# Ten inverse roots of a gated mixture-of-experts kernel moved from VectorE to GpSimd

## The chip, the core and the metric

The kernel runs on one core of a Trainium2 chip. The metric is the device time of one launch in microseconds (us). Engines are named as the profile names them: PE is TensorE, PEld its weight load, DVE is VectorE, ACT is ScalarE, POOL is GpSimd, and SP is the engine that issues most of the transfers. The queue of an engine is worked off in order: an instruction that waits holds back all that is written behind it.

## What is computed

`x` and `ctx` are 4096 tokens of 128 features, in 64 sequences of 64. In short:

```python
def reference(x, ctx, g_xattn, g_ffn, shared_w1, shared_w2, experts_w1, experts_w2, gate_w):
    q = layernorm(x)
    x = x + tanh(g_xattn) * (q + tril(ctx @ ctx.T) @ q)       # per sequence
    n = layernorm(x)
    shared = silu(n @ shared_w1.T) @ shared_w2.T
    top_gates, top_idx = top_k(n @ gate_w.T, 2)               # 2 of 8 experts
    gates = scatter(softmax(top_gates), top_idx)
    selected = sum_e gates[:, e] * (silu(n @ experts_w1[e].T) @ experts_w2[e].T)
    return x + tanh(g_ffn) * (shared + selected)

def layernorm(x):
    return (x - mean(x)) / sqrt(var(x) + 1e-5)
```

There are two layer norms, each over all 4096 tokens. The kernel does them in 8 groups, so there are 16 norms of one group.

## The kernel before

**Tiles and stages.** A tile is 128 tokens on the 128 partitions, a group is four tiles, and there are 8 groups (0 to 7). In the first stage, some 86 us long, each group passes through attention, the second norm, the gate, and the choice of two experts; the shared expert's matmuls fill the gaps of PE. The row of each token (its normalised features and what the gate chose) is written to a table in device memory, `x_dram`, sorted by expert: that is `scatter_x`, one indirect transfer for each tile and choice. In the second stage 71 blocks of 128 rows are loaded back from that table (`load_x`, by SP), transposed on PE (`transpose_rows`), sent through their expert (`up`, `down`), scaled, and written by `scatter_y` to `y_dram`. In the end the rows come back in token order and are added up.

**The norms.** `mean_variance` leaves the mean and the variance of a group in `mv`, on DVE. What follows is of two sorts. For the first norm of groups 0 to 3 and the second norm of groups 0 and 1, DVE's `for_power` writes minus the mean and the variance plus epsilon, and POOL's `norm` raises the latter to the power -0.5 (L448) and multiplies (L449). The other ten norms are done on DVE by `norms`, in three runs: an integer guess and three Newton steps, 13 short instructions in a row (L684 to L691), for four norms in the first run (first and second norm of groups 2 to 5, as far as due: first norms 4 and 5, second norms 2 and 3), four in the second (first norms 6 and 7, second norms 4 and 5) and two in the third (second norms 6 and 7). ACT's `centre_and_scale` (first norm, tile `q`, L551) and `normalise` (second norm, tile `n`, L561) wait for the result.

**The order.** All of it is written out by hand. DVE's loop over `s` runs `choose(s)` (the gate's two best and a running count, `tally`), `residual` (the attention's sum and the statistics of the second norm), `place(s)` (the row numbers, `slot`) and `statistics1`; at odd `s` the Newton run stood between `residual(s + 2)` and `choose(s)`. PE's `positions(s)` (L992) waits for the tally of `choose(s)`.

**POOL's queue.** After its constants POOL writes the rows: for groups 0 to 3 both choices of each tile, 32 transfers, that is stage 0 of the table; then the first choices of groups 4 to 7, 16 transfers, stage 1; then, in turn with the first sixteen `scatter_y`, their second choices, 16 transfers, stage 2. After every second transfer of groups 0 to 6, `pause` clears a spare tile (`spacer`, L500).

**SP's queue.** SP waits for all of stage 0 (`x_scattered[0]`) before it loads the blocks of the sets 0 to 2 (2, 4 and 4 blocks), for stage 1 before set 5, and for stage 2 before set 9 (blocks 34 to 37). PE transposes a set six blocks before it is used, in its own queue between the matmuls, so a set that has not landed stops PE:

```python
if sets[set_from[b] + X_SETS][0] == FULL:
    sp.wait_ge(padded_out, 16 * (E + 1))
    sp.wait_ge(x_scattered[2], 16 * STAGE_TILES[2])
load_x(set_from[b] + X_SETS)
```

Of the kernel before, what the change touches and what calls it, by code (L numbers as in the profile page):

```python
# [5 lines left out]
def flamingo_gated_moe(nc, xP, ctxT, g_both, sw1T, sw2T, w1T, w2T, gateT, outP):  # L6
    f32 = mybir.dt.float32
    bf16 = mybir.dt.bfloat16
    i32 = mybir.dt.int32
    u32 = mybir.dt.uint32  # L10
    ALU = mybir.AluOpType
# [4 lines left out]
    P = 128  # L16
# [9 lines left out]
    G = 4  # L26
    GROUPS = TILES // G
    GW = G * D
    EPS = 1e-5
# [81 lines left out]
    with stack:  # L111
        def sb(name, shape, dt=f32):
            return stack.enter_context(nc.sbuf_tensor(name, shape, dt))

        def sem(name):
            return stack.enter_context(nc.semaphore(name))
# [34 lines left out]
        rstd = sb("rstd", [P, GROUPS + 3, 2, G])  # L151
        shift = sb("shift", [P, GROUPS + 3, 2, G])
        neg_mean = sb("neg_mean", [P, GROUPS + 3, 2, G])
        half_bits = sb("half_bits", [P, 2, 2, G], i32)
        square = sb("square", [P, 2, 2, G])
        minus_half = sb("minus_half", [P, G])
        warm = sb("warm", [P, 512], bf16)
        spacer = sb("spacer", [P, 400])
# [81 lines left out]
        stats2_done = sem("stats2_done")  # L240
        rstd2_done = sem("rstd2_done")
        shift2_done = sem("shift2_done")
        pairs_done = sem("pairs_done")
        n_done = sem("n_done")
        nT_psum = sem("nT_psum")
        nT_done = sem("nT_done")
# [59 lines left out]
        def in_range(g):  # L306
            return 0 <= g < GROUPS
# [3 lines left out]
        def first(g):  # L311
            return g, 1

        def second(g):
            return g + 2, 0
# [108 lines left out]
        def _(pool):  # L424
# [52 lines left out]
            def block_constants():  # L477
                chained(pool.iota(block_start[:, :], pattern=[[P, USED]], base=0, channel_multiplier=0,
                                  allow_small_or_imprecise_dtypes=True))
                chained(pool.memset(ones_s[:, :], 1.0))  # L480
                chained(pool.memset(expert_step[:, :], 1.0))
                chained(pool.memset(expert_step[:, :].rearrange("p (i e) -> p i e", e=E)[:, :, E - 1], float(1 - E)))
                chained(pool.memset(expert_step[:, SEGMENTS - 1:], 0.0))
                chained(pool.memset(starts[:, SEGMENTS:], float(E * REGION)))
                chained(pool.memset(capped[:, 0:1], 0.0))
                chained(pool.memset(pad[:, :, :], 0.0))
                chained(pool.memset(pad[:, :, AT:AT + RANKED], -1.0))
                chained(pool.iota(pad[:, :, ID], pattern=[[P, PADS]], base=K * T, channel_multiplier=1,
                                  allow_small_or_imprecise_dtypes=True))
                pool.memset(unused[:, 0:1], 0.0).then_inc(consts_ready, 1)  # L490
# [16 lines left out]
            norm2(1)  # L507
            norm1(3)
            block_constants()
            for g in range(GROUPS):  # L510
                pool.wait_ge(slots_done, g + 1)
                for i, (t, k) in enumerate([(t, k) for t in range(G) for k in range(K if g < GB else 1)]):
                    scatter_x(g, t, k)
                    if i % 2 == 1 and g < GROUPS - 1:
                        pause()
            later = [(g, t) for g in range(GB, GROUPS) for t in range(G)]

# [18 lines left out]
        def _(act):  # L536
# [5 lines left out]

            def centre_and_scale(g):
                slot, kind = first(g)
                if g < GROUPS // 2:
                    act.wait_ge(shift1_done, g + 1)
                else:
                    act.wait_ge(pairs_done, g // 2 - 1)
                at_least(act, attn_psum, g - 1)
                for t in range(G):  # L550
                    act.activation(q[:, g % 2, t * D:(t + 1) * D], xres[:, tile(g, t)], ACT.Identity,  # L551
                                   bias=shift[:, slot, kind, t:t + 1], scale=rstd[:, slot, kind, t:t + 1]).then_inc(q_done, 1)

            def normalise(g):
                slot, kind = second(g)
                if g < 2:
                    act.wait_ge(shift2_done, g + 1)
                else:
                    act.wait_ge(pairs_done, g // 2)
                for t in range(G):  # L560
                    act.activation(n[:, g * G + t, 0:D], xres[:, tile(g, t)], ACT.Identity,  # L561
                                   bias=shift[:, slot, kind, t:t + 1], scale=rstd[:, slot, kind, t:t + 1]).then_inc(n_done, 1)
# [90 lines left out]
        def _(dve):  # L653
            step = [0]

            def chained(instruction):
                step[0] += 1
                instruction.then_inc(route, 1)
                dve.wait_ge(route, step[0])

            def mean_variance(g, slot_kind, which, part_done):
                slot, kind = slot_kind
                for t in range(G):
                    dve.bn_stats(stats[:, which, g % 2, t, :], xres[:, tile(g, t)]).then_inc(part_done, 1)  # L664
                dve.wait_ge(part_done, G * (2 * g + 1))
                for t in range(G):
                    dve.bn_aggr(mv[:, slot, kind, t, :], stats[:, which, g % 2, t, :]).then_inc(part_done, 1)
                dve.wait_ge(part_done, G * (2 * g + 2))
# [6 lines left out]
            def statistics1(g):  # L675
                dve.wait_ge(x_in[load_of[g]], 16)
                mean_variance(g, first(g), 0, stats1_part)

            def norms(slots, kinds):
                out, var = rstd[:, slots, kinds], var_eps[:, slots, kinds]
                bits, sq = half_bits[:, :, kinds], square[:, :, kinds]
                chained(dve.tensor_scalar(var, mv[:, slots, kinds, :, 1], EPS, None, ALU.add))  # L684
                chained(dve.tensor_scalar(bits, var.bitcast(i32), 1, None, ALU.logical_shift_right))
                chained(dve.tensor_scalar(out.bitcast(i32), bits, -1.0, float(0x5f3759df), ALU.mult, ALU.add))
                for _ in range(3):
                    chained(dve.tensor_tensor(sq, out, out, ALU.mult))
                    chained(dve.scalar_tensor_tensor(out=sq, in0=sq, scalar=-0.5, in1=var, op0=ALU.mult, op1=ALU.mult))
                    chained(dve.scalar_tensor_tensor(out=out, in0=sq, scalar=1.5, in1=out, op0=ALU.add, op1=ALU.mult))  # L690
                return dve.scalar_tensor_tensor(out=shift[:, slots, kinds], in0=mv[:, slots, kinds, :, 0], scalar=-1.0,  # L691
                                                in1=out, op0=ALU.mult, op1=ALU.mult)

            def mask_scores(g):
                if g == 0:
# [7 lines left out]
            def residual(g):  # L703
                if g == 0:
                    dve.wait_ge(tanh_done, 1)
                dve.wait_ge(attn_psum, g + 1)
                dve.scalar_tensor_tensor(out=xres[:, group(g)], in0=ps_q[:, :], scalar=tanh_g[:, 0:1],  # L707
                                         in1=xres[:, group(g)], op0=ALU.mult, op1=ALU.add).then_inc(x1_done, 1)
                dve.wait_ge(x1_done, g + 1)
                mean_variance(g, second(g), 1, stats2_part)  # L710

            def add_shared(g):
                dve.wait_ge(shared_out, g + 1)
# [136 lines left out]
            chained(dve.memset(restart[:, :, 0:1], 0.0))  # L850
            chained(dve.memset(so_far[:, :, G:], 0.0))
            statistics1(0)
            for_power(first(0)).then_inc(stats1_done, 1)
            statistics1(1)
            for_power(first(1)).then_inc(stats1_done, 1)
            mask_scores(0)
            mask_scores(1)
            residual(0)
            for_power(second(0)).then_inc(stats2_done, 1)
            statistics1(2)  # L860
            for_power(first(2)).then_inc(stats1_done, 1)
            residual(1)
            for_power(second(1)).then_inc(stats2_done, 1)
            mask_scores(2)
            statistics1(3)
            for_power(first(3)).then_inc(stats1_done, 1)
            for s in range(GROUPS):
                if s % 2 == 0:
                    choose(s)
                    if in_range(s + 3):  # L870
                        mask_scores(s + 3)
                    if in_range(s + 2):
                        residual(s + 2)
                    place(s)
                    for g in (s + 4, s + 5):
                        if in_range(g):
                            statistics1(g)
                else:
                    if in_range(s + 2):
                        residual(s + 2)  # L880
                    if in_range(s + 1):
                        norms(slice(s + 3, s + 5), slice(0, 2) if in_range(s + 3) else slice(0, 1)).then_inc(pairs_done, 1)
                    choose(s)
                    if in_range(s + 3):
                        mask_scores(s + 3)
                    place(s)
                    if s == GB - 1:
                        tables_early()
# [320 lines left out]
```

## Time and profile before

| | before |
|---|---|
| time, median of 3 runs | 240.94 us (240.44 to 241.21) |
| the profiled execution: time, and span of its instructions | 241.19 us, 239.4 us |
| busy: PE | 226.7 us (95%) |
| busy: POOL | 162.5 us (68%) |
| busy: ACT | 133.5 us (56%) |
| busy: DVE | 117.9 us (49%) |
| chain that ended last, share of PE | 76% |
| chain that ended last, share of DVE | 10% |

All times within the launch are microseconds from the start of the span. A row of the order of time gives start, duration, engine, line, operation, output and inputs, and in brackets how long the engine had been idle before it and what ended that. Shares of busy time are averages over stages that have different limits, so it matters which stage a row comes from.

### The profile page before, as it was taken

What the parts mean: (1) busy time and instruction counts of PE and PEld (TensorE: products, weight loads), DVE (VectorE), ACT (ScalarE), POOL (GpSimd) and SP (SyncE); (2) the same over time, 40 slices, a digit from 0 to 9 for tenths busy, and PEclk for the clock granted to TensorE, in tenths of its full rate; (3) what the DMA queues carried; (4) which work ended last, traced back from release to release, by engine and by line L of the source; (5) the groups of instructions that cost most, each with busy time, mean ns of one, the idle gap of its engine ahead of it and who ended that gap; (6) DMA issues with size and microseconds to landing.
All of it is one profiled execution on the core that took longest, in us unless ns stands there. A gap on an engine that the chain in (4) does not pass through costs nothing.

```text
span 239.4 us, 5975 instructions
## 1 busy us (share of the span) xinstructions
PE 226.7 (95%) x1681; PEld 196.9 (82%) x1686; DVE 117.9 (49%) x532; ACT 133.5 (56%) x302; POOL 162.5 (68%) x213
## 2 busy tenths in 40 slices
PE   7989979998999999999999999999999999999982
PEld 3656757766766679999999999999999999999951
DVE  3697994989785348369713331122202222087303
ACT  2657457567665524655666455655565555655530
POOL 4757678888888887577777778888745455466630
PEclk9999999999999999999999999999999999999999
DMA  5896311111713573557767836667877686799743
GB/s 178 308 401 257 114 50 54 51 50 52 231 56 88 138 227 91 148 160 187 168 171 153 238 106 192 196 205 230 244 218 210 202 235 189 217 342 370 237 154 143
DMA packets 30176, 43.47 MB, mean 182 GB/s; under 512 B 5201, under 2 KB 16209, under 8 KB 29889
## 3 DMA queue, kind: packets, MB, share of 16 engines
q1 hardware_dynamic: 25248, 33.13, 47.8%
q0 software_dynamic: 4320, 9.41, 11.1%
q10 hardware_dynamic: 576, 0.54, 0.7%
q8 instruction: 15, 0.25, 0.4%
q14 instruction: 17, 0.13, 0.2%
HBM read 30.45 MB, written 12.62 MB: 180 GB/s over the span
## 4 chain that ended last, share of the span: by engine, by line
PE 76%; DVE 10%; ACT 5%; DMA 2%; issue 2%; POOL 2%; POOLq 1%; SPq 0%; DVEq 0%; ACTq 0%
PE bank L1109 26%; PE bank L1132 25%; PE bank L1023 7%; PE bank L1015 6%; PE bank L1083 3%; PE bank L1030 2%; DVE stats L664 2%; PE bank L963 2%; ACT q L551 2%; PE bank L953 2%; ACT n L561 2%; DMA q<-y_rows 1%; DVE xres L707 1%; POOL y_rows L521 1%; PE bank L978 1%
## 5 line engine op out<-in xcount | busy, mean ns | idle before, releaser
L521 POOL DMA_INDIRECT y_rows<-y,dest x71 | 70.4, 992 | 38.8 <-ACT y L632 27.7
L494 POOL DMA_INDIRECT expert_rows<-n,slot x64 | 62.8, 982 | 20.0 <-issue 12.2
L1132 PE MATMUL bank<-w,hT 128*128 x568 | 74.5, 275 | 0.0
L1109 PE MATMUL bank<-xT,w_ring 128*128 128x128 f32 (+1 forms) x432 | 73.9, 308 | 0.0
L1132 PEld LDWEIGHTS bank<-w,hT 128*128 128x128 f32 x568 | 71.3, 192 | 1.6
L626 ACT ACTIVATE hT<-bank 128x512 f32<-128x512 f32 x71 | 42.5, 599 | 35.6 <-PE bank L1109 35.6
L1109 PEld LDWEIGHTS bank<-xT,w_ring 128*128 128x128 f32 x432 | 59.3, 192 | 1.8
L894 DVE COPY xT<-bank 128x512 f32<-128x512 f32 (+2 forms) x19 | 12.4, 655 | 80.0 <-PE bank L1083 80.0
L632 ACT ACTIVATE y<-bank,gate 128x128 f32<-128x128 f32 x71 | 26.1, 368 | 21.2 <-PE bank L1132 20.2
L1023 PEld LDWEIGHTS bank<-sw,sT 128*128 128x128 f32 x224 | 28.7, 192 | 9.0 <-issue 8.9
L1023 PE MATMUL bank<-sw,sT 128*128 128x128 f32 x224 | 29.7, 276 | 0.0
L1015 PE MATMUL bank<-nT,sw 128*128 128x512 f32 x56 | 28.9, 603 | 0.0
L580 ACT ACTIVATE sT<-bank 128x512 f32<-128x512 f32 x28 | 16.5, 591 | 17.1 <-PE bank L1015 17.1
L561 ACT ACTIVATE n<-xres,shift,rstd 128x128 f32<-128x128 f32 x32 | 13.1, 483 | 5.0 <-POOL shift L449 3.4
L664 DVE BATCH_NORM_STATS2 stats<-xres 128x6 f32<-128x128 f32 x64 | 13.9, 280 | 3.2 <-DMA xres<-in_xP 2.9
L551 ACT ACTIVATE q<-xres,shift,rstd 128x128 f32<-128x128 f32 x32 | 13.1, 481 | 3.6 <-POOL shift L449 3.6
L500 POOL MEMSET spacer<- 128x400 f32 x31 | 13.9, 449 | 0.0
L1083 PE MATMUL bank<-ident,x_ring 128*128 128x128 f32 x71 | 10.9, 273 | 0.0
L911 DVE TENSOR_TENSOR xres<-xres,nT 128x512 f32<-128x512 f32 x7 | 4.8, 692 | 11.7 <-DMA nT<-y_rows 11.4
L448 POOL TENSOR_TENSOR rstd<-var_eps,minus_half 128x4 f32<-128x4 f32 x6 | 6.1, 1018 | 5.6 <-DVE var_eps L673 5.5
L1015 PEld LDWEIGHTS bank<-nT,sw 128*128 128x128 f32 x56 | 8.7, 192 | 1.4 <-issue 0.9
L1030 PE MATMUL bank<-warm 128*128 128x512 bf16 x28 | 8.6, 452 | 1.3 <-DVE warm L848 1.3
(148 smaller groups left out, 217.8 us busy)
## 6 DMA issues: line engine op xcount, KB each, us to landing
w_ring<-in_w1T SPq DMA_DIRECT2D x54, 256.0 KB, 3.6
x_ring<-expert_rows SPq DMA_DIRECT2D x71, 72.5 KB, 2.5
w<-in_w2T SPq DMA_DIRECT2D x2, 1024.0 KB, 12.0
kT<-y_rows SPq DMA_DIRECT2D x8, 256.0 KB, 5.7
out<-xres SPq DMA_DIRECT2D x8, 256.0 KB, 3.4
nT<-y_rows SPq DMA_DIRECT2D x7, 256.0 KB, 4.5
xres<-in_xP SPq DMA_DIRECT2D x3, 512.0 KB, 6.7
kT<-in_ctxT SPq DMA_DIRECT2D x3, 512.0 KB, 7.1
```

Source lines behind the costliest of these rows:

```text
L494: pool.indirect_dma_start(out=x_dram[:, :], out_offset=bass.IndirectOffsetOnAxis(ap=slot[:, i, k:k + 1], axis=0), in_=n[:, i, :], in_offse ...
L521: pool.indirect_dma_start(out=y_dram[:, :], out_offset=bass.IndirectOffsetOnAxis(ap=dest[:, b:b + 1], axis=0), in_=y[:, j], in_offset=None ...
L551: act.activation(q[:, g % 2, t * D:(t + 1) * D], xres[:, tile(g, t)], ACT.Identity, bias=shift[:, slot, kind, t:t + 1], scale=rstd[:, slot ...
L561: act.activation(n[:, g * G + t, 0:D], xres[:, tile(g, t)], ACT.Identity, bias=shift[:, slot, kind, t:t + 1], scale=rstd[:, slot, kind, t: ...
L626: act.activation(hT[:, b % H_SLOTS], ps_up(b)[:, :], ACT.Silu).then_inc(hT_done, 1)
L632: act.activation(y[:, b % Y_RING], ps_y(b), ACT.Copy, scale=gate[:, b:b + 1]).then_inc(y_done, 1)
L664: dve.bn_stats(stats[:, which, g % 2, t, :], xres[:, tile(g, t)]).then_inc(part_done, 1)
L1015: pe.matmul(ps_sup[i % 2][:, :], sw1[:, j // 2 * P:(j // 2 + 1) * P], nT[:, group(g)], start=True, stop=True).then_inc(sup_psum, 1)
L1023: last = pe.matmul(ps_so[g - 1][:, cols], sT[:, (g - 1) % 2, c, cols], sw2[:, c * D:(c + 1) * D], start=(c == 0), stop=(c == HC - 1))
L1083: last = pe.transpose(ps_x[:, i * P:(i + 1) * P], x_ring[:, j, 0:D], ident[:, :])
L1109: last = pe.matmul(ps_up(b)[:, j * width:(j + 1) * width], w1_ring[:, w % W_RING, c * P:(c + 1) * P], xT[:, s % X_SETS, i * P:i * P + widt ...
L1132: last = pe.matmul(ps_y(b), hidden(b, c), w2[:, ds(at + c * D, D)], start=(c == 0), stop=(c == HC - 1))
```

## The change

`norms` goes, with its three calls and its two scratch tiles. `for_power` now ends every `statistics1` and every `residual` on DVE, so that each of the sixteen norms goes to POOL's `norm`. The second norm of group 2 stands ahead of POOL's first transfer; the other nine stand between its transfers, at the places that the table `between` names by group and number of the transfer in it. The clearing of the spare tile is left out in groups 0 to 3, and kept in groups 4 to 6. ACT waits for each norm by itself instead of for a pair of groups.

```diff
+            norm2(2)
+            between = {(0, 1): ((norm1, 4),), (0, 3): ((norm1, 5),), (0, 5): ((norm2, 3),),
+                       (1, 1): ((norm2, 4),), (1, 5): ((norm1, 6), (norm1, 7), (norm2, 5)),
+                       (2, 2): ((norm2, 6),), (2, 7): ((norm2, 7),)}
                 for i, (t, k) in enumerate([(t, k) for t in range(G) for k in range(K if g < GB else 1)]):
                     scatter_x(g, t, k)
-                    if i % 2 == 1 and g < GROUPS - 1:
+                    for norm_of, group_of in between.get((g, i), ()):
+                        norm_of(group_of)
+                    if i % 2 == 1 and GB <= g < GROUPS - 1:
                         pause()
...
             def centre_and_scale(g):
-                if g < GROUPS // 2:
-                    act.wait_ge(shift1_done, g + 1)
-                else:
-                    act.wait_ge(pairs_done, g // 2 - 1)
+                act.wait_ge(shift1_done, g + 1)
...
             def normalise(g):
-                if g < 2:
-                    act.wait_ge(shift2_done, g + 1)
-                else:
-                    act.wait_ge(pairs_done, g // 2)
+                act.wait_ge(shift2_done, g + 1)
...
             def statistics1(g):
                 mean_variance(g, first(g), 0, stats1_part)
+                for_power(first(g)).then_inc(stats1_done, 1)
...
-                    if in_range(s + 1):
-                        norms(slice(s + 3, s + 5), slice(0, 2) if in_range(s + 3) else slice(0, 1)).then_inc(pairs_done, 1)
                     choose(s)
```

On POOL, at the end of its constants and the start of its transfers (`pad` and `unused` belong to the constants, `expert_rows` is the table), there stood before:

```order
L487 MEMSET pad 128x15x8
L488 IOTA pad 128x15
L490 MEMSET unused 128x1
L494 DMA expert_rows<-n,slot 38016x145 x2
L500 MEMSET spacer 128x400
```

and there stands now:

```order
L485 IOTA pad 128x15
L487 MEMSET unused 128x1
L445 TENSOR_TENSOR rstd<-var_eps,minus_half 128x4
L446 TENSOR_TENSOR shift<-neg_mean,rstd 128x4
L491 DMA expert_rows<-n,slot 38016x145 x2
L445 TENSOR_TENSOR rstd<-var_eps,minus_half 128x4
L446 TENSOR_TENSOR shift<-neg_mean,rstd 128x4
L491 DMA expert_rows<-n,slot 38016x145 x2
```

One norm has come ahead of the first transfer, and norms stand where the clearings stood.

Further down POOL's queue, in groups 1 to 4, where the clearings alternated with pairs of transfers in the same way, there stands now:

```order
L491 DMA expert_rows<-n,slot 38016x145 x5
L445 TENSOR_TENSOR rstd<-var_eps,minus_half 128x4
L446 TENSOR_TENSOR shift<-neg_mean,rstd 128x4
L491 DMA expert_rows<-n,slot 38016x145 x5
L445 TENSOR_TENSOR rstd<-var_eps,minus_half 128x4
L446 TENSOR_TENSOR shift<-neg_mean,rstd 128x4
L491 DMA expert_rows<-n,slot 38016x145 x10
L497 MEMSET spacer 128x400
```

The two norms are the second norms of groups 6 and 7, inside group 2's transfers; the first clearing is now in group 4.

On DVE, between the statistics of group 3 and the choice of group 1 (MAX and MAX_INDEX), the last Newton step of the first run stood before:

```order
L688 TENSOR_TENSOR square<-rstd 128x16
L689 SCALAR_TENSOR_TENSOR square<-square,var_eps 128x16
L690 SCALAR_TENSOR_TENSOR rstd<-square,rstd 128x16
L691 SCALAR_TENSOR_TENSOR shift<-mv,rstd 128x16
L722 MAX n<-bank 128x8 x4
L725 MAX_INDEX n<-n,bank 128x8 x4
```

and there stands now:

```order
L661 BN_STATS stats<-xres 128x6 x4
L664 BN_AGGR mv<-stats 128x2 x4
L669 TENSOR_SCALAR neg_mean<-mv 128x4
L670 TENSOR_SCALAR var_eps<-mv 128x4
L708 MAX n<-bank 128x8 x4
L711 MAX_INDEX n<-n,bank 128x8 x4
```

The thirteen instructions of the run are gone, and the two of `for_power` stand behind each group's statistics.

## Rows read from the trace of the kernel before

**Rows 1.** PE, order of time: the places behind the three Newton runs
```profile
35.00 0.19 PE L992 MATMUL bank<-tally,before 128*128 128x32 bf16 x1 [1.46 <-DVE tally L739]
...
53.45 0.19 PE L992 MATMUL bank<-tally,before 128*128 128x32 bf16 x1
```

**Rows 2.** PEld, order of time: the place behind the third run
```profile
71.60 0.10 PEld L992 LDWEIGHTS bank<-tally,before 128*128 128x128 bf16 x1 [0.32 <-DVE tally L739]
```

**Rows 3.** DVE, order of time: the first Newton run, beginning and end
```profile
29.92 0.17 DVE L684 TENSOR_SCALAR var_eps<-mv 128x16 f32<-128x16 f32 x1
30.13 0.17 DVE L685 TENSOR_SCALAR half_bits<-var_eps 128x16 int32<-128x16 int32 x1
30.34 0.63 DVE L686 TENSOR_SCALAR rstd<-half_bits 128x16 int32<-128x16 int32 x1
...
32.88 0.17 DVE L691 SCALAR_TENSOR_TENSOR shift<-mv,rstd 128x16 f32<-128x16 f32 x1
```

**Rows 4.** ACT, order of time: the first norm of group 6
```profile
53.15 1.64 ACT L551 ACTIVATE q<-xres,shift,rstd 128x128 f32<-128x128 f32 x4
```

**Rows 5.** Windows: stretch, length, then busy time and count of PE, PEld, DVE, ACT, POOL, clock, DMA
```profile
97.00:149.00 52.00, 52.00 (x364) 49.12 (x364) 22.25 (x62) 30.85 (x71) 39.81 (x42) 1.00 0.65 169
```

**Rows 6.** POOL, order of time: two norms in a row
```profile
13.29 1.01 POOL L448 TENSOR_TENSOR rstd<-var_eps,minus_half 128x4 f32<-128x4 f32 x1 [1.64 <-DVE var_eps L673]
14.38 0.20 POOL L449 TENSOR_TENSOR shift<-neg_mean,rstd 128x4 f32<-128x4 f32 x1
14.75 1.01 POOL L448 TENSOR_TENSOR rstd<-var_eps,minus_half 128x4 f32<-128x4 f32 x1 [0.17 <-DVE var_eps L673]
```

**Rows 7.** DVE, order of time: ends of the statistics of second norms 0, 2 and 6
```profile
12.54 0.38 DVE L667 BATCH_NORM_AGGREGATE mv<-stats 128x2 f32<-128x6 f32 x4
...
24.39 0.38 DVE L667 BATCH_NORM_AGGREGATE mv<-stats 128x2 f32<-128x6 f32 x4
...
62.13 0.38 DVE L667 BATCH_NORM_AGGREGATE mv<-stats 128x2 f32<-128x6 f32 x4
```

**Rows 8.** POOL, order of time: transfers and clearings of stages 0, 1 and 2
```profile
25.58 1.19 POOL L494 DMA_INDIRECT expert_rows<-n,slot  x1 [1.45 <-DVE slot L761]
27.08 0.96 POOL L494 DMA_INDIRECT expert_rows<-n,slot  x1 [0.30 <-issue]
28.04 0.45 POOL L500 MEMSET spacer<- 128x400 f32 x1
28.76 0.97 POOL L494 DMA_INDIRECT expert_rows<-n,slot  x1 [0.28 <-POOL spacer L500]
30.04 0.96 POOL L494 DMA_INDIRECT expert_rows<-n,slot  x1 [0.30 <-issue]
...
71.43 0.96 POOL L494 DMA_INDIRECT expert_rows<-n,slot  x1 [0.30 <-issue]
...
97.57 0.96 POOL L521 DMA_INDIRECT y_rows<-y,dest  x1 [1.95 <-ACT y L632]
...
138.20 0.96 POOL L494 DMA_INDIRECT expert_rows<-n,slot  x1 [0.30 <-issue]
```

**Rows 9.** SP's waits from 130 to 145 us: who for whom, total, times, longest
```profile
SPq L286 <- DMA expert_rows<-n,slot: 4.7, 1, 4.7
```

**Rows 10.** SP, order of time: loads of sets 0 to 2, and of set 9
```profile
74.21 8.11 SPq L366 DMA_DIRECT2D x_ring<-expert_rows  x10
...
141.05 2.78 SPq L366 DMA_DIRECT2D x_ring<-expert_rows  x4
```

**Rows 11.** DMA issues, 70 to 100 us and 139 to 150 us: count, size, median us to landing
```profile
x_ring<-expert_rows SPq DMA_DIRECT2D x15, 72.5 KB, 3.0
...
x_ring<-expert_rows SPq DMA_DIRECT2D x8, 72.5 KB, 2.0
```

**Rows 12.** PE, order of time: transposes of set 1 and of set 9
```profile
87.94 0.60 PE L1083 MATMUL bank<-ident,x_ring 128*128 128x128 f32 x4
...
148.53 0.60 PE L1083 MATMUL bank<-ident,x_ring 128*128 128x128 f32 x4
```

More of the change, by code:

```diff
@@ L153, in flamingo_gated_moe @@
         neg_mean = sb("neg_mean", [P, GROUPS + 3, 2, G])
-        half_bits = sb("half_bits", [P, 2, 2, G], i32)
-        square = sb("square", [P, 2, 2, G])
         minus_half = sb("minus_half", [P, G])
@@ L242, in flamingo_gated_moe @@
         shift2_done = sem("shift2_done")
-        pairs_done = sem("pairs_done")
         n_done = sem("n_done")
@@ L677, in statistics1 @@
                 mean_variance(g, first(g), 0, stats1_part)
[L681 to L692, printed above, removed]
+                for_power(first(g)).then_inc(stats1_done, 1)
             def mask_scores(g):
@@ L710, in residual @@
                 mean_variance(g, second(g), 1, stats2_part)
+                for_power(second(g)).then_inc(stats2_done, 1)
             def add_shared(g):
@@ L852, in _ @@
             statistics1(0)
-            for_power(first(0)).then_inc(stats1_done, 1)
             statistics1(1)
-            for_power(first(1)).then_inc(stats1_done, 1)
             mask_scores(0)
@@ L858, in _ @@
             residual(0)
-            for_power(second(0)).then_inc(stats2_done, 1)
             statistics1(2)
-            for_power(first(2)).then_inc(stats1_done, 1)
             residual(1)
-            for_power(second(1)).then_inc(stats2_done, 1)
             mask_scores(2)
             statistics1(3)
-            for_power(first(3)).then_inc(stats1_done, 1)
             for s in range(GROUPS):
```

## Prediction

> **What bounds the kernel now.** I read the chain that ended last first: 76% of it is PE. The windows by stage then say where PE has air. From 97 to 149 us it is busy for 52.00 of 52.00 us [rows 5], so whatever the second stage gains or loses has to happen at its start, or by stopping PE. Air is in the first stage, so I looked in the order of time for what PE waits for behind the three Newton runs. Behind the first it waits 1.46 us for the tally, which DVE could not begin before the run was over; behind the second it does not wait at all [rows 1]; behind the third 0.32 us [rows 2]. That is all that DVE's Newton runs cost PE: 1.8 us.
>
> POOL looks free with 68%, but its queue does not: from its first transfer at 25.58 to the last of stage 2 at 138.20 it hardly stops; the one real wait is 1.95 us for the first scaled block at 97.57 [rows 8]. SP waits for that queue: 4.7 us long it stands before set 9 for the rows of stage 2 [rows 9], loads the four blocks from 141.05 on [rows 10], and PE transposes them at 148.53 [rows 12]. So what is added to POOL arrives at PE there, if it is more than the slack. That slack: the fourth load is issued 2.45 us after the first (2.78 less some 0.33 for the last issue itself), at 143.5, and lands 2.0 us later [rows 11], at 145.5; its transpose, the last of four in 0.60 us, begins about 148.9. **3.4 us.**
>
> **Part one: the runs leave DVE.** The first took from 29.92 to 33.05, 3.1 us for four norms [rows 3]. `for_power` comes in their place, four pairs between the statistics of group 2 and the choice of group 1; a pair is two instructions like those of 0.17 us in rows 3, so 0.2 to 0.3 us. The choice then begins about 2.1 us sooner, PE has no reason left to wait, and its 1.46 us go. What is late next there is PE itself, whose matmuls run up to that place. Behind the third run 0.32 us more go. Everything in PE's first stage, and with it DVE's statistics, then lies 1.5 us earlier from group 2 on and 1.8 us at its end. ACT must find each norm in time: the tightest is the first norm of group 6, which ACT needs at 53.15 less 1.5, 51.65 [rows 4], and which POOL, by the sum below, finishes at about 50.8. That is a slack of 0.8 us; were it gone, ACT's late `q` would push its next evacuations, and PE behind them, by what is missing.
>
> **Part two: the norms come to POOL.** One norm occupies its queue from the start of the power to the end of the product for 1.29 us; a second one right behind starts 1.46 us after the first [rows 6]. A clearing lengthened the way from one transfer to the next from 1.28 to 1.68 us, so it cost 0.41 us [rows 8], and without one a transfer comes every 1.27 us. Now forward:
> - The second norm of group 2 stands ahead of the first transfer. In rows 7 the statistics of norm 0 end at the aggregate that starts at 12.54, and POOL's power starts at 13.29 [rows 6]: 0.75 us. From 24.39 that makes 25.14, the norm ends 1.29 later, and the first transfer starts, with the usual 0.30 us, at 26.7 instead of 25.58: **1.1 us late**.
> - To the third transfer of group 2 there are 19 transfers: the first 1.50 us, 17 of 1.27, the last 0.96, and between them four single norms of 1.29 and three in a row of 4.21. POOL gets there at 60.1.
> - There it wants the second norm of group 6. Its statistics ended from 62.13 on [rows 7]; 1.5 us earlier and 0.75 us to the power, that is 61.4. **The new wait: 1.3 us**, with everything else of POOL's queue behind it. It also makes the sum robust: whatever was cheaper before this place is lost here again.
> - From 61.4: the norm, five transfers, a norm, eight transfers: the last of stage 0 ends at 80.5, where it was 72.4 (71.43 and 0.96 [rows 8]). **8.1 us late.** The first transfer of stage 1, with one more clearing gone, is 7.7 us late, and so is all of stage 1, whose clearings stay.
> - The 1.95 us wait for the first scaled block was POOL's reserve; all of it but the usual 0.30 is used up, and another 0.1 us further on. The last transfer of stage 2 is **5.9 us late**.
>
> **Part three: what PE sees of it.** First at set 1. The ten loads began at 74.21 [rows 10], now at 82.3; the sixth is issued 4.3 us later (five of the nine steps between ten issues), at 86.6, and lands, at 2.0 to 3.0 us [rows 11], between 88.6 and 89.6. Its transpose began near 88.3 (87.94 plus three of four [rows 12]). So the whole gain of 1.8 us is gone here and 0.3 to 1.3 us are lost. Then at set 9: loads from 146.95 on instead of 141.05, the fourth issued at 149.4, landed at 151.4, against a transpose that began at 148.9. **PE resumes 2.5 us later than before**; this takes in what was lost at set 1, as the time of these loads is POOL's alone. I take 2.0 us for the landing, since that is the median of just this stretch. After that nothing gives it back: PE had no air there [rows 5]. In the profiled execution 241.19 becomes 243.7; against the median of 240.94, which lies 0.25 us lower, it is **243.4 us**.
>
> **Bounds.** Below: if the wait inside group 2 does not arise, 1.3 us go; if of each norm only the 1.01 us of the power stay in the queue, because the product hides in the gap before the next transfer, another 0.2 to 0.3 for each of ten: POOL is then some 2.5 us late at stage 2, PE's gain at set 1 survives, and about 1 us of it remains, 240.0. Above: landings of 3.0 instead of 2.0 us add 1.0; DVE's statistics at their old time add 1.5 to the wait inside group 2 and so to everything behind it.
>
> **A rule on the shared port.** In the first Newton run a TENSOR_SCALAR at 30.34 took 0.63 us and ended with POOL's transfer of 30.04 to 31.00; its neighbour at 30.13 took 0.17 us inside the same transfer [rows 3, 8]. So DVE can be held back by POOL, but not by every instruction. The extra is 0.46 us at a time. `for_power` is made of two such instructions, and four of its pairs now stand between the statistics of group 2 and the choice of group 1, beside a POOL that no longer rests: up to 1.8 us if each pair is hit once. DVE has about 0.6 us to spare there (the choice 2.1 us sooner, PE ready for it 1.5 us sooner), so up to 1.2 us of the 1.5 would be lost. The Trainium skill, SBUF — State Buffer, section "SBUF: two separate sides", states it as a lock: whichever of GpSimd or a DVE instruction in a two-port mode starts first has the shared port pair for its whole length and the other blocks fully; by that rule the 0.17 us row should not be there, while the 0.63 us row is as it says. By the rule alone every pair that meets a transfer or a power would wait out what is left of it.
>
> **The rivals.**
> - *PE's whole gain lost to held-back statistics.* If the pairs of `for_power` wait for what is left of a power or a transfer (0.5 to 1.0 us each), DVE's choice of group 1 comes as late as before, the statistics of group 6 end at their old time, POOL waits 2.8 instead of 1.3 us inside group 2, and set 9 comes 1.5 us later still: 244.9. For it speaks the 0.63 us row, against it its neighbour. This is what the lock that the Trainium skill states in SBUF — State Buffer would give if most pairs met it. Chance 0.15.
> - *The lateness is mostly absorbed.* The lower bound in part: POOL 3 to 4 us late at stage 2, set 9 just in time, the gain used up at set 1. Between 240.2 and 241.7. Against it: the wait inside group 2 hangs on DVE and PE, not on the norms' price. Chance 0.10.
> - *Faster.* The gain of 1.8 us stays whole if POOL is less than 1.6 us late at stage 2 (slack 3.4 less 1.8) and less than 5 us at stage 0. That needs norms that cost about what a clearing did, 0.41 us, through overlap of power and transfer. 239.1 to 240.2. No row shows such an overlap: each instruction of POOL in rows 6 and 8 starts after the one ahead of it has ended. Chance 0.07.
> - *It does not do what it says.* The order shows the runs gone and the norms in place, so there is nothing to price.
>
> **How the numbers follow.** The forecast has 0.68. Slower by over 0.3%, which is about what a measurement here can tell from no change, takes in the forecast and the first rival: 0.83. Within 0.3%: 0.10. Faster: 0.07. The range goes from 241.2, which leaves out the faster case and most of the one in between, to 245.6, which takes in the first rival and part of a longer landing on top.
>
> **What would show it.** Behind the places of the first and third Newton run PE waits no longer for the tally. POOL shows a wait of about 1.3 us for `var_eps` at the second norm of group 6. SP's loads of sets 0 to 2 begin near 82, those of set 9 near 147, after a wait for stage 2 of about 10 us in place of 4.7. PE idles before set 9's transposes, which it never did, waiting for loads. I am wrong if those transposes start without a wait, if POOL reaches its first `scatter_y` before 101, or if ACT or DVE show new waits for POOL in the first stage.

## The result and the profile after

| | before | after |
|---|---|---|
| time, median of 8 runs each | 240.49 us (240.12 to 241.28) | 246.79 us (245.94 to 247.41) |
| ratio to before | | 1.025, interval 1.0227 to 1.0272 |
| the profiled execution: time, and span | 241.19 us, 239.4 us | 246.79 us, 245.1 us |
| mean granted clock of TensorE | 0.999 | 0.982 |
| busy: PE, POOL, DVE | 226.7, 162.5, 117.9 us | 229.9, 168.7, 111.7 us |

The change costs 6.3 us where 2.5 were forecast (243.4 after 240.94). The order of time of PE, after, at the places behind the first and the third Newton run of before (start, duration, and in brackets the idle time before it, if any):

```profile
33.04 0.18 PE L970 MATMUL bank<-tally,before 128*128 128x32 bf16 x1
...
69.25 0.20 PE L970 MATMUL bank<-tally,before 128*128 128x64 bf16 x1
```

Both waits for the tally [rows 1, 2] are gone, and PE is 2.0 us earlier at the first place (33.04 after 35.00). Of that, 0.34 us is there already at the tally before it (22.28 after 22.62), ahead of any Newton run. POOL's order of time in the same kernel, at the first transfer, at the second norm of group 6, at the end of stage 0, at the first scaled block, at the longest transfer and at the last of stage 2:

```profile
26.25 1.18 POOL L491 DMA_INDIRECT expert_rows<-n,slot  x1 [0.18 <-issue]
...
60.80 1.04 POOL L445 TENSOR_TENSOR rstd<-var_eps,minus_half 128x4 f32<-128x4 f32 x1 [1.72 <-DVE var_eps L670]
...
78.81 0.96 POOL L491 DMA_INDIRECT expert_rows<-n,slot  x1 [0.30 <-issue]
...
103.38 0.96 POOL L524 DMA_INDIRECT y_rows<-y,dest  x1 [0.30 <-ACT y L629]
...
107.17 2.02 POOL L491 DMA_INDIRECT expert_rows<-n,slot  x1 [0.30 <-issue]
...
144.94 0.96 POOL L491 DMA_INDIRECT expert_rows<-n,slot  x1 [0.30 <-issue]
```

The queue is late, much as forecast: stage 0 ends at 79.8 instead of 72.4 [rows 8], 7.4 us later (8.1 were forecast), and stage 2's last transfer starts 6.7 us later (5.9). SP's wait before set 9 and its loads, after:

```profile
SPq L283 <- DMA expert_rows<-n,slot: 11.6, 1, 11.6
...
81.59 7.95 SPq L363 DMA_DIRECT2D x_ring<-expert_rows  x10
...
147.80 2.77 SPq L363 DMA_DIRECT2D x_ring<-expert_rows  x4
```

The wait was 4.7 us [rows 9], the loads began at 74.21 and 141.05 [rows 10]. What PE makes of it, the order of time of PE after, at the end of set 1 and at sets 9 and 10:

```profile
88.14 0.33 PE L1061 MATMUL bank<-ident,x_ring 128*128 128x128 f32 x1 [0.30 <-DMA x_ring<-expert_rows]
...
149.81 0.30 PE L1061 MATMUL bank<-ident,x_ring 128*128 128x128 f32 x1 [1.19 <-DMA x_ring<-expert_rows]
150.67 0.33 PE L1061 MATMUL bank<-ident,x_ring 128*128 128x128 f32 x1 [0.55 <-DMA x_ring<-expert_rows]
151.38 0.47 PE L1061 MATMUL bank<-ident,x_ring 128*128 128x128 f32 x1 [0.39 <-DMA x_ring<-expert_rows]
152.26 0.48 PE L1061 MATMUL bank<-ident,x_ring 128*128 128x128 f32 x1 [0.41 <-DMA x_ring<-expert_rows]
...
162.31 0.60 PE L1061 MATMUL bank<-ident,x_ring 128*128 128x128 f32 x4
```

Set 1 ends at 88.47, 0.07 us before its old end of 88.54 [rows 12]: by then waits for the loads of sets 0 and 1 have used up the gain of the first stage. The four transposes of set 9, 0.60 us in one go before [rows 12], come one by one, each when its block has landed. But look at the last row: set 10 starts 9.57 us after the end of set 9 (152.74 to 162.31). Before, that was 6.90 us (149.13 to 156.03), for the same matmuls. The windows show the main reason. The columns are those of [rows 5]; the clock stands before the two DMA figures at the end:

```profile
148.00:150.00 2.00, 0.81 (x7) 0.57 (x5) 0.00 (x0) 0.74 (x2) 1.72 (x3) 1.00 0.39 95
150.00:152.00 2.00, 0.92 (x3) 0.33 (x2) 0.00 (x0) 0.00 (x0) 1.53 (x3) 0.73 0.52 134
152.00:154.00 2.00, 1.74 (x4) 1.31 (x5) 1.13 (x4) 0.00 (x0) 1.59 (x2) 0.50 0.85 238
154.00:156.00 2.00, 2.00 (x9) 1.81 (x9) 0.46 (x2) 0.60 (x1) 1.72 (x3) 0.50 0.69 206
156.00:158.00 2.00, 2.00 (x9) 1.69 (x8) 0.00 (x0) 0.37 (x1) 1.44 (x3) 0.56 0.59 152
158.00:160.00 2.00, 2.00 (x17) 1.90 (x16) 0.00 (x0) 1.60 (x5) 1.67 (x2) 1.00 0.77 230
```

While PE stands still the granted clock goes from 1.00 (2.4 GHz) to 0.50 (1.2 GHz), and it stays there after PE is busy again: windows of 2.00 us in which PE is busy throughout hold 9 records of matmuls instead of 17. The Trainium skill, TensorE: Matmul & The Clock Gate, section "Part 1: The HAM clock gate (the "warmup" mystery)", has just these two levels, the lower one for an engine that has idled; the trace agrees with its 0.50.

So the 5.60 us between the two profiled executions (246.79 less 241.19) are: **3.61** at the end of set 9's transposes (152.74 less 149.13), **2.67** from there to set 10 (9.57 less 6.90), -0.58 from set 10 to the end of the span (82.79 less 83.37), and -0.10 outside the span.

### The profile page after: what moved, and what is told of

It is laid out like the page before. It is cut to its first block, busy times and chain, and to the rows that moved or that the text cites. A ratio compares the mean times of both kernels' runs of the same rounds, so it can differ in the third digit from the quotient of the medians.

```text
span 245.1 us, 5949 instructions
## 1 busy us (share of the span) xinstructions
PE 229.9 (94%) x1681; PEld 198.4 (81%) x1686; DVE 111.7 (46%) x513; ACT 133.1 (54%) x302; POOL 168.7 (69%) x217
## 4 chain that ended last, share of the span: by engine, by line
PE 68%; POOL 8%; ACT 5%; DMA 5%; DVE 5%; issue 4%; SPq 3%; DVEq 0%; ACTq 0%
PE bank L1087 24%; PE bank L1110 24%; POOL expert_rows L491 6%; PE bank L993 4%; PE bank L1001 4%; PE bank L1061 3%; PE bank L941 2%; DMA expert_rows<-n,slot 2%; DMA x_ring<-expert_rows 2%; ACT n L558 2%; ACT q L551 2%; PE bank L931 2%; PE bank L1149 2%; DMA xres<-in_xP 1%; PE bank L1142 1%
## 5 line engine op out<-in xcount | busy, mean ns | idle before, releaser
L491 POOL DMA_INDIRECT expert_rows<-n,slot x64 | 63.8, 997 | 18.2 <-issue 16.2
L1087 PE MATMUL bank<-xT,w_ring 128*128 128x128 f32 (+1 forms) x432 | 75.7, 313 | 0.0
L1110 PE MATMUL bank<-w,hT 128*128 x568 | 75.3, 277 | 0.0
L1110 PEld LDWEIGHTS bank<-w,hT 128*128 128x128 f32 x568 | 72.3, 194 | 1.8
L1087 PEld LDWEIGHTS bank<-xT,w_ring 128*128 128x128 f32 x432 | 60.3, 194 | 2.3 <-issue 0.2
L445 POOL TENSOR_TENSOR rstd<-var_eps,minus_half 128x4 f32<-128x4 f32 x16 | 16.4, 1028 | 8.1 <-DVE var_eps L670 8.0
L1061 PE MATMUL bank<-ident,x_ring 128*128 128x128 f32 x71 | 12.5, 282 | 4.1 <-DMA x_ring<-expert_rows 4.1
L1061 PEld LDWEIGHTS bank<-ident,x_ring 128*128 128x128 f32 x71 | 8.7, 142 | 5.7 <-DMA x_ring<-expert_rows 3.9
L941 PEld LDWEIGHTS bank<-q,scores 128*128 128x128 f32 x64 | 7.9, 191 | 2.1 <-issue 2.1
```

What stands on the lines that cost most here:

```text
L491: pool.indirect_dma_start(out=x_dram[:, :], out_offset=bass.IndirectOffsetOnAxis(ap=slot[:, i, k:k + 1], axis=0), in_=n[:, i, :], in_offse ...
L1061: last = pe.transpose(ps_x[:, i * P:(i + 1) * P], x_ring[:, j, 0:D], ident[:, :])
L1087: last = pe.matmul(ps_up(b)[:, j * width:(j + 1) * width], w1_ring[:, w % W_RING, c * P:(c + 1) * P], xT[:, s % X_SETS, i * P:i * P + widt ...
L1110: last = pe.matmul(ps_y(b), hidden(b, c), w2[:, ds(at + c * D, D)], start=(c == 0), stop=(c == HC - 1))
```

## The experiments

**Is it the clock?** The changed kernel, with something for PE to do while it waits for set 9:

```diff
+                if s == set_of[FULL]:
+                    for _ in range(12):
+                        pe.matmul(ps_x[:, :], warm[:, 0:P], warm[:, :], start=True, stop=True)
```

> The changed kernel, with twelve extra matmuls on a tile of zeros into the bank that the transposes of set 9 overwrite, put right before them; the result is unchanged. Theory (two losses: PE stands still for set 9, and the standstill then costs it the full clock for some 6.6 us): the loads of set 9 still begin near 147.8, the transposes still end near 152.6, but the granted clock stays at 1.00 and the way from the end of set 9's transposes to the start of set 10's takes 6.9 us as in the kernel before, not 9.7. Time 246.8 less 2.8, about 244. Rival (the clock row is a by-product, the late loads alone cost all six microseconds): no change, 246.5 to 247.

Measured: 244.21 us, 1.0169 (1.0139 to 1.0199). PE's order of time at the place, and a window of this kernel:

```profile
148.76 2.75 PE L1059 MATMUL bank<-warm 128*128 128x512 bf16 x12
151.35 0.60 PE L1064 MATMUL bank<-ident,x_ring 128*128 128x128 f32 x4
...
158.85 0.60 PE L1064 MATMUL bank<-ident,x_ring 128*128 128x128 f32 x4
```

```profile
152.00:154.00 2.00, 2.00 (x15) 1.86 (x14) 1.50 (x6) 0.85 (x2) 1.72 (x3) 1.00 0.78 233
```

Set 10 starts 3.46 us sooner than in the changed kernel. Of that 0.79 us lie ahead of the end of set 9 (its loads began at 146.22, not 147.80), and 2.67 us behind it: 6.90 us from set 9 to set 10, as before the change, with a clock of 1.00 in every window from 146 to 166 us. Work that computes nothing makes the kernel 2.6 us faster. That the time behind the standstill is a loss of its own is shown, but not all of the 2.67 us is the clock. The filling also lets the four transposes run in one go. Where the last one comes alone and the clock stays at 1.00, as in the profiled execution of the run with half the lateness below, set 10 starts 7.26 us after set 9, 0.36 more than 6.90. Of the 9.57 us that leaves about 2.3 us for the clock.

**Is POOL's lateness enough?** The kernel before, with all Newton runs on DVE, and a second clearing behind each of the 16 in groups 0 to 3:

```diff
                     if i % 2 == 1 and g < GROUPS - 1:
                         pause()
+                        if g < GB:
+                            pause()
```

> The kernel before, with a second clearing of the spare tile behind each of the sixteen in groups 0 to 3, so that POOL's queue gets late by 16 times 0.52, 8.3 us, at stage 0 and some 6.5 at stage 2, and nothing of the norms is touched. Theory (the lateness of POOL's queue does it): SP's loads of set 9 begin near 147.6, PE stands still some 3 us ahead of set 9, its clock falls behind that, 245.5 to 246.5. Rival 1 (the lateness costs only the standstill): about 243.6. Rival 2 (it is the norms' move itself, by ACT or DVE waiting for POOL): no change, 240.5.

Measured: 245.59 us, 1.021 (1.0191 to 1.0229). Set 9's loads in SP's order of time, and PE's windows:

```profile
147.18 2.79 SPq L366 DMA_DIRECT2D x_ring<-expert_rows  x4
```

```profile
152.00:154.00 2.00, 2.00 (x5) 1.48 (x5) 1.44 (x6) 0.00 (x0) 1.69 (x3) 0.50 0.84 232
154.00:156.00 2.00, 2.00 (x12) 1.86 (x12) 0.00 (x0) 0.83 (x2) 1.42 (x3) 0.68 0.59 161
```

Not one norm is moved, and the kernel loses 5.3 us where the change loses 6.3. The clock falls to 0.50 here too, for a shorter time (8.57 us from set 9 to set 10). The lateness of the queue is cause enough.

**And if POOL is not late?** The change without the clearings that it keeps in groups 4 to 6:

```diff
-                    if i % 2 == 1 and GB <= g < GROUPS - 1:
-                        pause()
```

> The changed kernel without the six clearings that were left in groups 4 to 6. POOL's queue comes 6 times 0.41, 2.5 us, sooner from stage 1 on: loads of set 9 from 145.4, the last landing near 149.8, a standstill of about 1 us instead of 3.5 us. Theory (the clock falls only behind the long standstill): clock at 1.00, the time 1.0 us above the kernel before, 241.5. Rival (any standstill ahead of set 9 costs the clock): 243.5 to 244.5. If the clearings were needed to keep the transfers apart: transfers of more than 0.96 us each on POOL and no gain, 246.8.

Measured: 240.57 us, 1.0014 (0.9997 to 1.0031): 6.2 us back for six clearings, more than expected. PE's order of time at set 9:

```profile
148.17 0.60 PE L1059 MATMUL bank<-ident,x_ring 128*128 128x128 f32 x4
```

No wait, and a clock of 1.00 in every window up to 160 us. The loads began at 143.17, 4.6 us earlier, which is more than six clearings at 0.41: the transfers of 2.02, 1.39 and 1.44 us that POOL has in the changed kernel at 107.17, 97.88 and 143.20 are absent here. Six of the ten executions took 239.95 to 240.58 us and four 241.22 to 241.50; the trace is of one of the six (240.17).

**Only the first run moved.** The kernel before, with the four norms of the first run on POOL, the second and third run left on DVE, and no clearing in groups 0 to 3 (waits of ACT and `for_power` to match):

```diff
+            norm2(2)
+            between = {(0, 1): ((norm1, 4),), (0, 3): ((norm1, 5),), (0, 5): ((norm2, 3),)}
...
-                    if i % 2 == 1 and g < GROUPS - 1:
+                    for norm_of, group_of in between.get((g, i), ()):
+                        norm_of(group_of)
+                    if i % 2 == 1 and GB <= g < GROUPS - 1:
                         pause()
...
-                    if in_range(s + 1):
+                    if s in (3, 5):
```

> Only the first of the three Newton runs is taken off VectorE: its four norms (first norm of groups 4 and 5, second norm of 2 and 3) go to POOL at the places of the change, the second and third run stay on VectorE, and the clearings of groups 0 to 3 are left out. POOL: 1.1 us and three norms of 1.27 more, sixteen clearings of 0.41 less, so stage 0 ends some 1.5 us sooner than in the kernel before and set 9 never waits. Theory (the gain of 1.5 us behind the first run is real and the change only lost it at sets 1 and 9): 240.5 less 1.5, 238.5 to 239.2. Rival (the gain is given back somewhere in the first stage anyway): 240.3 to 240.8.

Measured: **238.31 us, 0.9907** (0.9889 to 0.9924), faster than both kernels. PE's order of time, at the place of the first run and at set 9:

```profile
33.26 0.18 PE L994 MATMUL bank<-tally,before 128*128 128x32 bf16 x1
...
146.33 0.60 PE L1085 MATMUL bank<-ident,x_ring 128*128 128x128 f32 x4
```

The wait of 1.46 us [rows 1] is gone, set 9 starts 2.2 us earlier than in [rows 12], and it does not wait, since its loads begin at 138.82. Behind the third run, which is still on DVE here, PE is at 69.46, where the changed kernel is at 69.25; that one was 0.21 us ahead already at 22.28, before any run. So moving the other six norms brings PE nothing that shows. And the 2.0 us are not the four norms' alone: the clearings that this version leaves out too give 0.9 us by themselves (the run with the clearings alone, below).

**Half the lateness.** The kernel before, with the second clearing in groups 0 to 2 only (12 more):

```diff
+                        if g < GB - 1:
+                            pause()
```

> The kernel before with a second clearing behind twelve of the sixteen clearings (those of groups 0 to 2), a smaller dose of what the run with sixteen did: 12 times 0.47 us, so the loads of set 9 begin near 145.3, the last lands near 150.0, and PE stands still about 1.2 us ahead of set 9 in place of 3.2. Theory (the clock falls only behind the longer standstill): clock 1.00 behind set 9 and 241.4 to 242.0. Rival (any standstill there costs the clock): 243.5 to 244.5.

Measured: 244.55 us, 1.0172 (1.0138 to 1.0206), four runs: 243.43 and 243.86 us with a mean clock of 1.00, 245.23 and 245.28 us with 0.993. It does not tell the theories apart by its time, as the loads began at 146.42 and not at 145.3 (again a transfer of 2.02 us at 107.15). It shows something else. PE's order of time in the profiled execution, the one of 243.43 us:

```profile
148.38 0.27 PE L1085 MATMUL bank<-ident,x_ring 128*128 128x128 f32 x1
149.20 0.33 PE L1085 MATMUL bank<-ident,x_ring 128*128 128x128 f32 x1 [0.55 <-DMA x_ring<-expert_rows]
150.03 0.33 PE L1085 MATMUL bank<-ident,x_ring 128*128 128x128 f32 x1 [0.50 <-DMA x_ring<-expert_rows]
150.94 0.33 PE L1085 MATMUL bank<-ident,x_ring 128*128 128x128 f32 x1 [0.58 <-DMA x_ring<-expert_rows]
...
158.53 0.60 PE L1085 MATMUL bank<-ident,x_ring 128*128 128x128 f32 x4
```

PE waits 1.63 us here and the clock stays at 1.00, with 7.26 us from the end of set 9 (151.27) to set 10. The two executions with a lower mean clock took 1.6 us more; they have no trace, so that their clock fell behind set 9 is likely, not shown.

**The clearings alone.** The kernel before, without the clearings in groups 0 to 3, norms where they were:

```diff
-                    if i % 2 == 1 and g < GROUPS - 1:
+                    if i % 2 == 1 and GB <= g < GROUPS - 1:
```

> The kernel before with one part of the change alone: no clearing in groups 0 to 3, the norms as they were. POOL's stage 0 ends 6.4 us sooner and SP loads set 0 from about 68, but nothing on PE waits for that. Theory: the same as before, 240.1 to 240.7. Rival (without clearings the transfers disturb each other or the engines beside them): transfers longer than 0.96 us and a slower kernel.

Measured: 239.73 us, 0.9968 (0.9957 to 0.998). Slightly faster, where no difference was expected: set 9 starts at 147.44 instead of 148.53. DVE's order of time in this kernel, the first Newton run from its second instruction on, and the choice behind it:

```profile
29.67 0.40 DVE L685 TENSOR_SCALAR half_bits<-var_eps 128x16 int32<-128x16 int32 x1
30.11 0.17 DVE L686 TENSOR_SCALAR rstd<-half_bits 128x16 int32<-128x16 int32 x1
...
32.29 0.39 DVE L722 MAX8 n<-bank 128x8 f32<-128x8 f32 x4
```

From the first instruction of the run (29.46) to the choice it is 2.83 us; before it was 3.06 (29.92 to 32.98). But that lead is not the missing clearings': with 16 and 12 clearings more the matmul behind the first run starts as early (34.31 and 34.25; 34.26 here, 35.00 before). Theirs is what comes later. Behind the third run PE is at 70.57 here, and at 71.51, 71.51 and 71.61 in those three kernels, so leaving them out is worth about 1 us in the first stage; by which instruction is not shown. And in none of the three versions that keep the third run in place with more or fewer clearings does the tally's weight load wait behind it: the 0.32 us of [rows 2] are not shown to be the run's.

**The norms alone.** The change, with the clearings in groups 0 to 3 kept:

```diff
-                    if i % 2 == 1 and GB <= g < GROUPS - 1:
+                    if i % 2 == 1 and g < GROUPS - 1:
                         pause()
```

> The other part of the change alone: all norms on POOL between its transfers, and the clearings of groups 0 to 3 kept. POOL is later than in the changed kernel by sixteen clearings of 0.41 less the wait of 1.7 us in group 2, that is by 4.9 us: loads of set 9 near 152.7, transposes of set 9 ended near 157.6, 8.5 us later than in the kernel before, and 2.7 us more for the clock behind it. Theory: 251 to 252.5. Rival (PE's gain and other slack take up a part): 248 to 250.

Measured: 253.53 us, 1.0521 (1.0489 to 1.0553), a little more than expected. The loads of set 9 begin at 154.19, set 10 starts 9.78 us after set 9, and there is a new wait in ACT's order of time, for the first norm of group 6:

```profile
53.26 1.65 ACT L551 ACTIVATE q<-xres,shift,rstd 128x128 f32<-128x128 f32 x4 [1.99 <-POOL shift L446]
```

That is the norm to which the prediction gave a slack of 0.8 us; in the changed kernel POOL finishes it at 50.35 and ACT starts at 51.08 without a wait.

**The wait inside group 2.** The change, with the second norm of group 6 two transfers later:

```diff
-                       (2, 2): ((norm2, 6),), (2, 7): ((norm2, 7),)}
+                       (2, 4): ((norm2, 6),), (2, 7): ((norm2, 7),)}
```

> The changed kernel with the second norm of group 6 two transfers further down POOL's queue, behind the fifth transfer of group 2 instead of the third, where its statistics are there. The wait of 1.7 us goes. Theory (the wait is a part of POOL's lateness like any other): loads of set 9 about 1.7 us sooner, near 146.1, a standstill of some 2 us; 244.8 if the clock falls behind it, 242.3 if not. Rival (the wait is only moved, to ACT or to the next norm): 246.8.

Measured: 244.42 us, 1.0153 (1.0133 to 1.0173). The loads of sets 0 to 2 begin at 79.92 and those of set 9 at 146.32, 1.7 and 1.5 us sooner: the wait was part of the lateness. The clock still falls.

**The small version once more, without any clearing.** The kernel with only the first run moved, and the clearings of groups 4 to 6 taken out too:

```diff
-                    if i % 2 == 1 and GB <= g < GROUPS - 1:
-                        pause()
```

> The version that moves only the first run's four norms, now without the clearings of groups 4 to 6 as well. Theory (POOL counts only when its rows come after PE wants them): in that version the four loads of set 9 began at 138.82, so the fourth landed near 143.3, while PE wanted it at 146.6; POOL has 3.3 us to spare, and six clearings fewer only add 2.4 us to that. Time as before this edit, 238.0 to 238.6. Rival (every clearing costs PE something through DVE, wherever it stands): six clearings fewer give another 0.5 us, 237.6 to 237.9.

Measured: 238.44 us, 0.9916 (0.9904 to 0.9929), the same as with them. The edit that gave 6.2 us to the changed kernel is worth nothing where POOL is in time. But it did not add to POOL's reserve, as was expected: the loads of set 9 begin at 139.20, not sooner than the 138.82 with the clearings, since POOL waits 4.52 us for the first scaled block where it waited 1.98.

**The change with both mends.** The norm of group 6 two transfers later, and no clearings:

```diff
-                       (2, 2): ((norm2, 6),), (2, 7): ((norm2, 7),)}
+                       (2, 4): ((norm2, 6),), (2, 7): ((norm2, 7),)}
...
-                    if i % 2 == 1 and GB <= g < GROUPS - 1:
-                        pause()
```

> The change, with the second norm of group 6 two transfers later and no clearing left in groups 4 to 6. Theory (the change loses by POOL's lateness alone): the first edit brought the loads of sets 0 to 2 from 81.6 to 79.9 and the second those of set 9 from 147.8 to 143.2; together 79.9 and 141.5. Set 9 is then in time, and set 1 costs PE at most 0.5 us of the 1.8 gained: 238.9 to 239.6, faster than before, clock 1.00 around set 9. Rival (something else in the change costs PE or ACT time too): no better than the change without those clearings, 240.3 to 240.8.

Measured: 239.23 us, 0.9945 (0.9927 to 0.9963). All sixteen norms on POOL, and faster than before, though not by as much as with four. PE's order of time at set 9:

```profile
146.59 0.49 PE L1059 MATMUL bank<-ident,x_ring 128*128 128x128 f32 x3
147.32 0.33 PE L1059 MATMUL bank<-ident,x_ring 128*128 128x128 f32 x1 [0.24 <-DMA x_ring<-expert_rows]
```

It is right at the edge: the last block lands 0.24 us late (loads from 142.92 on, not 141.5, with a transfer of 2.03 us at 105.28), and the clock stays at 1.00.

## Why the prediction was wrong

The sign was right, and so was the way from POOL's queue to PE's standstill. What follows from the standstill was not in the sum: 246.79 us lies outside 241.2 to 245.6. By its steps:

- **The runs leave DVE: held for the first run.** No wait behind the first and third run; PE is 2.0 us earlier at the first place, 1.6 without the 0.34 us that were there before, where 1.5 were forecast. The third run's 0.32 us are not shown to be its own (the run with the clearings alone). ACT's first norm of group 6 came in time.
- **The norms come to POOL: held.** First transfer 26.25 (forecast 26.7); POOL at the second norm of group 6 at 59.08 (60.1), where it waits until 60.80 (61.4), so for 1.72 us (1.3); last of stage 0 ending at 79.8 (80.5); loads of sets 0 to 2 from 81.59 (82.3); first scaled block at 103.38 (7.7 us late less 1.65 of the wait: 103.6).
- **Set 1 uses up the gain: held, without the loss on top.** Of PE's gain, 0.07 us are left behind set 1; a further loss of 0.3 to 1.3 us was forecast there.
- **"PE resumes 2.5 us later than before": too small by 1.1.** Loads of set 9 from 147.80, not 146.95: 0.85 us. POOL's transfers of over 0.96 us between the first scaled block and the end of stage 2 come to 2.36 us above that length, before to 1.30; the one of 2.02 us at 107.17 is the longest. The landing was right: the chain of waits has the fourth load at 150.24 and 1.98 long, and PE starts it at 152.26. Of the remaining 0.25, 0.15 is that the last transpose took 0.48 us at the lower clock, where one by itself took 0.33 at a clock of 1.00 (the run with half the lateness).
- **"After that nothing gives it back": the step that failed.** The text asked only whether PE has air to catch up, and took the matmuls behind set 9 at their old duration. They took 2.67 us more: about 2.3 because the standstill brought the clock down to 0.50 until nearly 158 us, and some 0.4 because the last transpose came alone. The term was missing altogether; with it (243.4 and 1.1 and 2.7) the sum is 247.2, and 246.6 with the 0.58 us that come back from set 10 on, for which no reason is shown. The first experiment takes this term away and lands at 244.21, with 0.79 us that its earlier loads gave in the profiled execution.
- **The rivals.** The held-back statistics did not come: the first transfer came 0.45 us sooner than forecast, the wait in group 2 was 1.72 and not 2.8 us, and `for_power` took its 0.17 us nearly everywhere. That the lateness is absorbed did not come either. The faster case asked for a POOL less than 1.6 us late at stage 2; the versions that won are near that: 238.31 us with loads of set 9 at 138.82, and 239.23 us with loads 1.9 us late.

## What to carry to other kernels

Before moving work to an engine with idle time, add up its queue to the transfers that the bottleneck waits for: here POOL was 68% busy and had 3.4 us to give. Moving four norms gained 2.0 us (with the missing clearings, which give 0.9 alone), moving all ten lost 6.3, and moving all ten with both mends gained 1.2; the six norms more brought PE nothing. If the sum says that a busy PE will stand still, add what may be lost behind the standstill as a term of its own, with a chance (here 2.7 us on 2.5 of waiting, about 2.3 of it by the clock; 0.4 us, and no fall of the clock, on 1.6 of waiting in one execution with half the lateness). Then look whether PE can be kept busy, or whether one edit on the late queue avoids the standstill and with it both prices.

## What was not expected of the hardware

- **The clock behind a standstill.** From set 9's end to set 10's start it is 6.90 us at full clock with the transposes in one go, and 7.26 at full clock with the last one alone (half the lateness, and both mends). With a fall of the clock it is 9.57 after, 8.57 with the late POOL, 8.92 with the norm of group 6 moved, 9.78 with all clearings kept. The ten executions of the changed kernel, eight of them those of the table, fall into two groups: those with a mean clock of 0.982 or 0.983 took 246.74 to 247.41 us, those with 0.993 took 244.74 to 246.26.
- **Transfers that POOL issues beside a long look-up on DVE.** DVE's order of time after:

```profile
106.97 1.39 DVE L773 TENSOR_TENSOR passed<-upto,block_start 128x1184 f32<-128x1184 f32 x1
108.40 1.39 DVE L775 TENSOR_TENSOR steps<-passed,expert_step 128x1184 f32<-128x1184 f32 x1
```

The transfer that began 0.20 us after the first of these took 2.02 us, 1.06 more than usual; the look-up had 1.19 us left. No run took the look-ups away, but a transfer's place against them moves from version to version, and the twelve traces agree:

| transfer's start after that of the first look-up, us | its length, us | kernels |
|---|---|---|
| 0.19 to 0.21 | 2.02 to 2.03 | after, half the lateness, wait moved, both mends |
| 0.41 | 1.81 | norms alone |
| 0.71 | 1.51 | PE kept busy |
| 0.92 to 0.93 | 1.29 to 1.30 | before, late POOL, first run only, clearings alone |
| 1.24 to 1.25 | 0.99 | no clearings in groups 4 to 6, first run without any clearing |

Wherever it began, the transfer ended 2.21 to 2.24 us after the look-up's start, 0.8 us after its end: it is held until the look-up is over. The transfer that meets the second look-up 0.29 us before its end is 0.16 us longer than usual, after and before (109.50, 1.12; 109.41, 1.12). The Trainium skill, SBUF — State Buffer, section "SBUF: two separate sides", has it for a VectorE instruction with two inputs in SBUF, as both look-ups are, and a GpSimd one that reads SBUF, that whichever starts first keeps the shared port pair for its whole instruction. The rows agree where the look-up is first. In the two kernels of the last line an earlier transfer began 0.01 and 0.02 us ahead of the look-up; it took 0.96 us and the look-up 1.41, so the look-up was not held until the transfer's end, and there the measurement departs from the page. Which port it is, no run shows.
